# A transformer layer with a mixture of experts: one VectorE addition moved ahead of the router's top-k weights

**Profiler page.** One profiled execution on the slowest core, in us unless ns is written; L12 is line 12 of the kernel. 1 busy time (PEld: TensorE's weight loads), 2 busy tenths in 40 slices (PEclk: granted clock), 3 DMA queues, 4 the chain that ended last, 5 costly groups with the idle time before them and its releaser, 6 DMA issues.

```text
span 895.0 us, 17991 instructions
## 1 busy us (share of the span) xinstructions
PE 879.0 (98%) x6374; PEld 850.6 (95%) x6374; DVE 702.2 (78%) x1729; ACT 325.6 (36%) x727; POOL 535.8 (60%) x576
## 2 busy tenths in 40 slices
PE   8799999999999999999999999999999999999998
PEld 6699899999999999999999999999999999999998
DVE  5878677887887878878878778788788787787875
ACT  3668533333333333332332332333333333323322
POOL 6447454666666656666566566666665665666643
PEclk9999999999999999999999999999999999999999
DMA  8900010222122221221221212212212212122112
GB/s 296 360 31 1 21 34 19 47 86 73 53 83 59 65 85 39 80 82 44 84 71 54 83 46 80 84 42 83 78 48 83 69 56 83 43 82 78 48 67 71
DMA packets 33421, 66.96 MB, mean 75 GB/s; under 512 B 4722, under 2 KB 23796, under 8 KB 32948
## 3 DMA queue, kind: packets, MB, share of 16 engines
q1 hardware_dynamic: 23300, 39.77, 11.9%
q0 software_dynamic: 9312, 25.44, 10.6%
q10 hardware_dynamic: 720, 0.59, 0.3%
HBM read 31.96 MB, written 33.82 MB: 73 GB/s over the span
## 4 chain that ended last, share of the span: by engine, by line
PE 91%; DVE 2%; issue 0%; ACT 0%; DVEq 0%
PE psum L693 28%; PE psum L694 27%; PE psum L695 27%; PE psum L812 3%; PE psum L680 2%; PE psum L725 2%; PE psum L735 1%; PE psum L737 1%; DVE region L1348 1%; PE psum L795 0%; DVE region L1371 0%; PE psum L816 0%; DVE region L1387 0%; DVE region L1345 0%; DVE region L1350 0%
## 5 line engine op out<-in xcount | busy, mean ns | idle before, releaser
L1548 POOL TENSOR_TENSOR hid_lo<-region,hid_hi 128x384 fp32r<-128x384 f32 x220 | 223.9, 1018 | 242.3 <-ACT hid_hi L1052 241.6
L693 PE MATMUL psum<-xT_hi,wgu_hi 128*128 128x384 f32 x880 | 295.8, 336 | 0.0
L694 PE MATMUL psum<-xT_lo,wgu_hi 128*128 128x384 f32 x880 | 295.4, 336 | 0.0
L695 PE MATMUL psum<-xT_hi,wgu_lo 128*128 128x384 f32 x880 | 295.3, 336 | 0.0
L1052 ACT ACTIVATE hid_hi<-region 128x384 fp32r<-128x384 f32 x220 | 115.7, 526 | 408.7 <-DVE region L1371 408.7
L693 PE MATMUL psum<-wdn_hi,hid_hi 128*128 128x256 f32 x660 | 192.5, 292 | 1.7 <-DVE region L1387 1.0
L695 PE MATMUL psum<-wdn_hi,hid_lo 128*128 128x256 f32 x660 | 185.8, 282 | 0.0
L694 PE MATMUL psum<-wdn_lo,hid_hi 128*128 128x256 f32 x660 | 185.6, 281 | 0.0
L693 PEld LDWEIGHTS psum<-xT_hi,wgu_hi 128*128 128x128 f32 x880 | 165.7, 188 | 0.3 <-ACT ctxT L1010 0.3
L694 PEld LDWEIGHTS psum<-xT_lo,wgu_hi 128*128 128x128 f32 x880 | 165.7, 188 | 0.0
L695 PEld LDWEIGHTS psum<-xT_hi,wgu_lo 128*128 128x128 f32 x880 | 165.2, 188 | 0.0
(11 more groups left out here) (192 smaller groups left out, 1025.2 us busy)
## 6 DMA issues: line engine op xcount, KB each, us to landing
out<-region SPq DMA_DIRECT2D x20, 768.0 KB, 3.3
compact_rows<-keep SPq DMA_DIRECT2D x1, 8448.0 KB, 25.6
compact_rows<-region SPq DMA_DIRECT2D x21, 256.0 KB, 2.2
ctxT<-in_w_ffn SPq DMA_DIRECT2D x3, 1280.0 KB, 11.6
compact_rows<-region SPq DMA_DIRECT2D x21, 128.0 KB, 1.7
region<-compact_rows,out_idx POOLq DMA_INDIRECT x125, 3.3
region<-biased_rows,table_idx POOLq DMA_INDIRECT x66, 2.7
region<-in_w_qk SPq DMA_DIRECT2D x2, 512.0 KB, 8.4
```

The source lines that it names most:

```text
L693: mm(o, lhs[0], rhs[0], start=start, stop=False)
L694: mm(o, lhs[0], rhs[1], start=False, stop=False)
L695: return mm(o, lhs[1], rhs[0], start=False, stop=stop)
L1548: G.tensor_tensor(hid_lo[:, slot, :], hid[:, j % 2, :], hid_hi[:, slot, :].bitcast(F32), ALU.subtract).then_inc(hlo_done, 1)
```

**Old kernel.**

- time, median of 3: 897.25 us (896.65 to 898.73)
- profiled execution, its time: 896.86 us
- its span: 895.0 us
- TensorE busy: 879.0 us (98%)
- VectorE busy: 702.2 us (78%)
- GpSimd busy: 535.8 us (60%)
- ScalarE busy: 325.6 us (36%)
- sum L1348 in `softmax_out`, 22 times: min 1.051, median 1.436, max 1.825 us

**Computes.**

```python
scores = softmax(x @ router_w)                 # 8 experts
topk_w, topk_idx = top_k(scores, 6)
g = einsum('td,edf->etf', x, w_gate)
u = einsum('td,edf->etf', x, w_up)
f_all = einsum('etf,efd->ted', silu(g) * u, w_down)
y = sum(take(f_all, topk_idx) * topk_w)
y = y + glu_mlp(x, ws_gate, ws_up, ws_down)    # a shared expert, as two more blocks
h = h + y
```

**Change tried.** In the first step of every chunk, VectorE's addition of the old chunk's third tile (`back(2)`) stood behind `softmax_out` of the new chunk. Now it stands ahead of it. For p above 0 nothing changes, and nothing in the other engines' programs does.

```diff
@@ -1420,13 +1420,13 @@
                     back(0)
                     back(1)
                     hidden(c, 2 * p + 1)
-                    if p == 0:
-                        softmax_out(c, par)
                     if p == 1 and not last:
                         residual(nxt, npar, 1)
                     if p == 3 and not last:
                         x_low(nxt, npar, 1)
                     back(2)
+                    if p == 0:
+                        softmax_out(c, par)
                     if p == 2 and not last:
                         normalise(nxt, npar)
```

**Forecast.** The prediction took TensorE as the bound, busy 879.0 of 895.0 us. Minus 1.0 us for three waits, plus 0 to 0.45 us coming back, gave about -0.8 us: 896.4 us, range 895.3 to 897.7.

**After the run.** Run time stayed within half a per cent, up by 0.45%.

The changed kernel takes 900.95 us (median; 900.1 to 904.77), the kernel before in the same comparison 897.25 us. The ratio is 1.0045, 95% interval 1.0029 to 1.0062: slower by about 4 us. The prediction of 896.4 us, range 895.3 to 897.7, missed in size and in direction.

The account below looks back on a forecast made before the run.

Parts of the forecast that it names:

- the waits for the moved addition go: TensorE, second down product of a new chunk: its three listed waits for addition L1387 vanish, minus 1.0 us.
- that TensorE waited in three chunks only: TensorE, 120 to 880 us: it waits for VectorE only 3 times, 1.0 us in all, each for the moved addition.
- the others have room: Third down product: up to 0.15 us returns in three chunks with long L1348; other chunks, L1348 median 1.436 us, lose nothing.
- the weights 0.6 us later, the following work 0.2 us at most: VectorE: about 0.2 us idle, router's weights some 0.6 us later, following work at most 0.2 us later as 0.42 us moves.
- The way to the other side: L1348 takes 1.8 us or more everywhere; late weights cost 21 chunks 0.15 us each, 3.1 us: 899.4 us; slower: 0.05.

**Why the prediction was wrong.**

**Main cause of the loss.** The kernel works in 22 chunks. Near the head of each, VectorE computes the hidden product of block 1 and then the router's weights, which begin with a ranking of four like operations (L1342, L1345, L1346, L1348, 0.36 us each when free) with all inputs in SBUF. GpSimd's subtraction for the low half of hidden block 1 (`hid_lo`, 1.02 us) holds whichever of them meets it until 0.2 us behind its own end. Before the change the first three operations of the ranking were already done by then and the hold fell on the fourth (1.44 us instead of 0.36). After it the moved addition and its wait for the product put the ranking 0.53 us later, the hold falls on the second (1.47 us), and two operations more, 0.40 and 0.36 us, stand behind it. The router's weights come 0.6 us later and hidden block 2 starts 0.35 us later; GpSimd's later work follows it and holds VectorE again. TensorE, which sets the time, ends each ordinary chunk in 35.54 us instead of 35.31. What shows it: with that subtraction cut to 2 of its 384 columns, the new order took 889.8 us and the old one 889.47, 35.07 us a chunk in both, so the order has no price without the subtraction's holds, the first and the one that follows later in the chunk; and with the addition put between the third and the fourth operation of the ranking, inside the stretch that is held anyway (L1253, later in the chunk, stays at 0.39 us), the kernel took 891.31 us, 6 us less than the kernel before.

The Trainium skill, "SBUF — State Buffer", section "SBUF: two separate sides", calls the port pair that VectorE and GpSimd share "an exclusive lock, not a bandwidth split", taken by a VectorE operation with two SBUF inputs (against a GpSimd operation that reads SBUF) or in a two-port mode, or by GpSimd, whichever starts first; the loser blocks fully. The traces agree as to who is held: the held operation of the ranking ends 0.2 us behind GpSimd's, be it the second or the fourth, and the weighted additions, with an input in PSUM, stay at a median of 0.475 us. As to who starts first the records do not bear it out: in an ordinary chunk before the change L1348 starts at 472.17, 0.19 us ahead of the recorded start of the subtraction, and it is L1348 that is held.

**Right: the waits for the moved addition go.** The three that the profile lists (1.0 us) went. The addition ran early, as forecast.

**Wrong: that TensorE waited in three chunks only.** The prediction took the idle that the profile shows on TensorE, 3 times and 1.0 us, for all of it. The ordinary chunk waits there too, by some 0.17 us at the gap and 0.25 us with the slower restart; the matmul records, 0.34 us long, leave no idle between them, and the trace put it on the weight loads, as 7.2 us in 21 times; with the addition between the third and fourth operation of the ranking 0.2 us of that is left, once. In a long chunk the listed idle is 0.34 us, but TensorE lost 0.62. The possible gain was therefore about 5 us, not 1: 35.31 us a chunk against the 35.07 of the kernels without these waits.

**Wrong, the failing step: "the others have room".** The prediction found that in a long chunk the first weighted addition would end just when TensorE, freed of its wait, wants the bank (the third down product writes the bank that this addition reads), allowed 0 to 0.15 us for it in three chunks, and gave the other chunks room since their sum L1348 is shorter. Only two of the three have a long sum; the third listed wait stands in the last chunk, where L1348 takes 1.06 us. And TensorE had been waiting for VectorE in the ordinary chunks as well, and the distance between the two engines is the same there: before the change that addition ends 0.54 us ahead of the third down product in the long chunk and 0.55 us in an ordinary one. The change takes TensorE's 0.25 us of waiting away and makes the addition 0.36 us later, which uses it up. In an ordinary chunk after the change the addition ends at 14.83 us behind the router product and the third down product starts at 14.98, where an unhindered one would start at about 14.75 (matmuls there follow each other in 0.12 us, this one came after 0.35). With the restart TensorE loses 0.32 us there (0.29 to 0.38), in every ordinary chunk, more than the 0.25 us gained at the second down product. In the long chunk that the prediction had worked out it loses 0.65 us, not up to 0.15.

**Right in size for the weights, wrong for what follows: the weights 0.6 us later, the following work 0.2 us at most.** The weights were 0.6 us later, the following hidden block 0.35, since taking the 0.42 us addition from between them freed only 0.27 us. The prediction also treated 1.82 us as the length of L1348. It is the end of a stretch that is fixed by GpSimd, and the operation that ran into it was another. That the weights still came 0.6 us later is in part luck: the ranking starts 0.53 us later, and the hold hid its first part but left two operations behind it.

**Missing from the sum: a second hold.** The three-column addition L1253 took 0.692 us instead of 0.382 and the normalisation L1259 of the next chunk's rows 1.63 us instead of 1.43, both where they meet later `hid_lo` work. The transposes of the next chunk so came to wait, 20 times, 5.2 us in the records of the weight loads, of which about 0.15 us a chunk is loss. Moving the first weighted addition forward, which took the wait at the third down product away, left the chunk at 35.53 us (901.87 us in all): the time came back at L1253, which took 1.00 us.

**The way to the other side, in part what happened.** The prediction's way to a slower kernel, late weights for the third down product in all 21 chunks, 0.15 us each, 899.4 us, names the place where most of the loss arose, at less than half its size, and without the wait at the transposes. It stood at a chance of 0.05. Its condition, L1348 at 1.8 us in every chunk, wasn't needed: L1348 took 0.36.

Sum by the traces: in an ordinary chunk -0.25 (second down product) + 0.32 (third) + 0.15 (transposes) = 0.22 us, against 0.23 between the chunk lengths; 4.36 us over the 21 chunk lengths, of which the first, with no old chunk behind it, stayed the same within 0.02 us and two long ones became 0.17 us longer. Measured between the medians: 3.7 us.

The longer hold of 1.8 us in two of the chunks is the same hold, met earlier. In both, VectorE idles 0.35 us just ahead of the hidden product of block 0, a wait for which the profile shows no releaser (twice, 0.7 us in all, in both kernels). GpSimd's work for block 0 and what follows it come later by that much, up to the subtraction of block 1, which ends 3.12 us behind the start of block 1's hidden product there and 2.73 in an ordinary chunk.

Open: where that idle of 0.35 us comes from, and which share the hold on L1253 and that on L1259 have in the wait at the transposes.

**What to carry to other kernels.**

When one of several like operations on VectorE takes three times its length (here 1.44 us instead of 0.36), another engine may be holding it up to a fixed time: look for work on GpSimd that ends with it. Where there is some, operations that read PSUM go into that stretch, not ahead of it; here that was worth 6 us against the kernel before and nearly 10 against the change. On a TensorE that looks busy all the time, look at the start-to-start spacing of the matmuls in an ordinary chunk, not only in those where an idle is listed; a gap of 0.34 us instead of 0.17, twenty times, was five times the wait that was listed. If one wait is removed, align both traces at a fixed event of the chunk and see where the lead is given back.

**What the hardware showed unexpectedly.**

A VectorE operation on three columns, with one tensor input in SBUF, took 1.69 us when it fell on GpSimd's 1.02 us subtraction, against 0.20 us where it started 0.17 us ahead of that subtraction's end. The hold can also begin ahead of the start that the trace gives for GpSimd's subtraction. L1253, at 490.04, would have been done by 490.24, but ended behind the subtraction recorded from 490.66 to 491.68. In the chunk with the long sum before the change, L1348 at 401.16 would at its free length of 0.36 us have ended at 401.52, and took 1.82 us, with this subtraction:

```profile
401.74 1.02 POOL L1548 TENSOR_TENSOR hid_lo<-region,hid_hi 128x384 fp32r<-128x384 f32 x1
```

How far GpSimd's recorded starts can be trusted to this precision, no run shows. The end of the hold was sharper: 0.02 to 0.05 us behind the subtraction's end for L1253, 0.21 to 0.24 us for the ranking's operations. Indirect DMA issues by themselves, 0.95 to 1.21 us on GpSimd, did not hold VectorE: in the kernel before, L1345 took 0.36 us within one of them in 18 chunks, and L1352, an operation on 24 columns with one tensor input, 0.17 us in 20.
